# Splitting the query's bias-and-scale between ScalarE and VectorE, and 24 matmuls on the identity at the start, in an 8-core attention-and-FFN kernel

## The chip, the cores and the metric

The kernel runs on all 8 cores of one Trainium2 chip (two dies of four cores). Each core has its own 4 of the 32 sequences, and there is no traffic between cores. The metric is the device time of one launch in microseconds, that of the slowest core. Profiles are of one execution; times inside them are microseconds from the start of the slowest core's span, which is core 2 here.

## The reference

Input x is 32 x 2048 x 1024. Two blocks follow each other, each with a layer norm before it, a layer norm behind it and a residual:

```python
k, v, q = x @ Wk.T + bk, x @ Wv.T + bv, x @ Wq.T + bq
def step(state, (k_t, v_t, q_t)):
    out_t = state @ q_t
    return DECAY * state + LR * outer(v_t, k_t), out_t
attn = scan(step) @ Wo.T + bo
ffn = (silu(x @ wg.T) * (x @ wu.T)) @ wd.T
x = x + layernorm(attn(layernorm(x)))
x = x + layernorm(ffn(layernorm(x)))
```

M (the width of q, k, v) is 128, the hidden width of the FFN 3072, and the FFN's weights are integers times 1/127.

## The kernel before, in words

**Tiles.** A core's 4 sequences are two groups of 2 (`GPB`), and a sequence of 2048 is 16 chunks of 128 (`C`). A tile is one chunk of both sequences of a group, 256 tokens, so a core has 32 tiles, numbered 0 to 31. Inside a chunk the scan is done as masked matmuls, and between chunks the state goes on in `stf` and `stb`.

**Two halves of a tile.** `build_A` lists the attention half A of a tile as some 140 steps (each a small function that emits one instruction or a short group): load X, row statistics by ScalarE (L259, L263), an inverse square root in 17 tiny VectorE operations (L228 to L240), the normalized `xhat` (L313), its transposes on TensorE (L322, L326), the projections q, k, v (L335), their bias (q: L343 on VectorE, with the decay `lamq` multiplied in; k and v: L347 and L351 on ScalarE), transposes of k and v (L355, L358), `khat` and `vtm` (L362, L365), and then for each of the two sequences the scores (L371), the mask (L374), the outputs (L380, L383), the new state (L389, L395 to L399), the output projection (L407, L411), its layer norm and residual (L247 to L250, L421, L426), and a second `xhat` for the FFN (L437). PSUM banks 4 and 5 alone serve all of A, so many of its steps wait for the reader of the step before in the same bank.

`emit_F` is the FFN half F. It transposes `xhat` (L509, L512), and then loops over 24 slices j of 128 hidden units: eight matmuls for the gate into bank 2 (L534), Silu by ScalarE (L539), eight matmuls for the up projection into bank 3 (L545), four of the down projection of slice j-1 (L524), and the product `hT` by VectorE (L554), which also frees bank 3 for the next slice. The epilogue of a tile (copies L567, layer norm, L582, L586, store) is queued and done in the next tile's F.

**What sets the order.** All engines' queues are written out by one Python pass: A of tile t+1 is drained from the queue `AQ` into F of tile t. In each slice j from 1 to 20, three steps of `AQ` are emitted behind Silu, two behind the down projection, and then, behind `hT` and up to four entries of the epilogue queue `EPI_REST`, three more:

```python
                if 1 <= j < NJ - 3:
                    drain(AQ, 3)
...
                if j > 0:
                    emit_down(j - 1)
                if 1 <= j < NJ - 3:
                    drain(AQ, 2)
...
                drain(EPI_REST, 4)
                if 1 <= j < NJ - 3:
                    drain(AQ, 3)
```

That is eight steps a slice, counted and not timed. In slice 6 the step L343 is the last of the two behind the down projection; in the same slice the four epilogue entries are a small product (L288) and the two residuals of the tile before (L582, L586 four times each). `Plan.emit` records what each step reads and writes, and puts semaphore waits in front of it; each engine then runs its own list in order.

**Start.** The weights are loaded once, by 9 small DMAs and 72 of the FFN's weights (L213 to L217) on the GpSimd queue, while tile 0 runs. A of tile 0 has no F beside it.

Of the kernel before, what the change touches and what calls it, by code (L numbers as in the profile page):

```python
# [10 lines left out]
AF = mybir.ActivationFunctionType  # L11
ALU = mybir.AluOpType
# [4 lines left out]
GPB = 2  # L17
NGRP = BPC // GPB
C = 128
# [90 lines left out]
def _build(nch=S // C):  # L110
# [26 lines left out]
    with es:  # L137
# [12 lines left out]
        qt = sbuf("qt", [128, GPB * C], BF16)  # L150
# [13 lines left out]
        identb = sbuf("identb", [128, 128], BF16)  # L164
        lamq = sbuf("lamq", [128, GPB * C], BF16)
# [3 lines left out]
        bq_s = sbuf("bq_s", [M, 1], F32)  # L169
# [13 lines left out]
        bank = [psum(f"pb{i}", [128, 512], F32) for i in range(8)]  # L183
        bankbf = [b[:].bitcast(BF16) for b in bank]

        P = Plan()
# [23 lines left out]
        for j in range(NJ):  # L210
# [5 lines left out]
                wu_sb[:, j * 1024:(j + 1) * 1024].rearrange("p (dc h) -> p dc h", dc=ND), s), writes=(("wu", j),))  # L216
            P.emit("pool", lambda E, j=j: E.dma_start(wd_sb[:, j * 1024:(j + 1) * 1024], wdb[j]), writes=(("wd", j),))  # L217

        def rsqrt_step_list(pt, cols, eps):
            u, t_, i_, r_ = uu[pt], tt[pt], ui[pt], rr[pt]  # L220
            lo, hi = cols.start, cols.stop
            ku, kt_, ki = ("uu", pt, lo), ("tt", pt, lo), ("ui", pt, lo)
            vsrc = agg[pt][:, 2 * lo + 1: 2 * hi: 2]
            vkeys = tuple(("agg", pt, b) for b in range(lo, hi))
            cs = slice(lo, hi)
            y = i_[:, cs].bitcast(F32)
            steps = [
                lambda: P.emit("dve", lambda E: E.tensor_scalar(u[:, cs], vsrc, eps, None, ALU.add), reads=vkeys, writes=(ku,)),  # L228
                lambda: P.emit("dve", lambda E: E.tensor_copy(t_[:, cs], u[:, cs].bitcast(I32)), reads=(ku,), writes=(kt_,)),
                lambda: P.emit("dve", lambda E: E.tensor_scalar(t_[:, cs], t_[:, cs], -0.5, MAGIC, ALU.mult, ALU.add), reads=(kt_,), writes=(kt_,)),  # L230
                lambda: P.emit("dve", lambda E: E.tensor_copy(i_[:, cs], t_[:, cs]), reads=(kt_,), writes=(ki,)),
            ]
            for _ in range(3):
                steps += [
                    lambda: P.emit("dve", lambda E: E.tensor_mul(t_[:, cs], y, y), reads=(ki,), writes=(kt_,)),  # L235
                    lambda: P.emit("dve", lambda E: E.tensor_mul(t_[:, cs], t_[:, cs], u[:, cs]), reads=(kt_, ku), writes=(kt_,)),  # L236
                    lambda: P.emit("dve", lambda E: E.tensor_scalar(t_[:, cs], t_[:, cs], -0.5, 1.5, ALU.mult, ALU.add), reads=(kt_,), writes=(kt_,)),  # L237
                    lambda: P.emit("dve", lambda E: E.tensor_mul(y, y, t_[:, cs]), reads=(ki, kt_), writes=(ki,)),  # L238
                ]
            steps.append(lambda: P.emit("dve", lambda E: E.tensor_copy(r_[:, cs], y), reads=(ki,),  # L240
                                        writes=tuple(("rr", pt, b) for b in range(lo, hi))))
            return steps
# [49 lines left out]
        def build_A(ti, g, cidx):  # L292
            par = ti % 3
            Xc = X[par]
            A = []

            def xk(lb):
                return ("X", par, lb)
# [3 lines left out]
            for lb in range(GPB):  # L302
# [3 lines left out]
                    writes=(xk(lb),)))  # L306
            for lb in range(GPB):
                A += stats_act(0, lb, [Xc[:, lb * D:lb * D + 512], Xc[:, lb * D + 512:lb * D + 1024]],
                               [(xk(lb),), (xk(lb),)], x1T[:, 0:512], ("x1T", 0, 0))
            A += rsqrt_step_list(0, slice(0, GPB), 1e-5)  # L310
            A.append(("PRO_BARRIER", ti - 1))
            for lb in range(GPB):
# [3 lines left out]
                    reads=(xk(lb), ("agg", 0, lb), ("aggm", 0, lb), ("rr", 0, lb)), writes=(("xhat", lb),)))  # L316
            for lb in range(GPB):
                bk_ = 4 + lb

                def trs(lb=lb, bk_=bk_):  # L320
# [8 lines left out]
                    reads=(("bank", bk_),), writes=tuple(("x1T", dc, lb) for dc in range(ND))))  # L329
            x1keys = tuple(("x1T", dc, lb) for dc in range(ND) for lb in range(GPB))  # L330

            def proj(wsb, wkey, bnk):
                def f():
                    for dc in range(ND):
                        mm(lambda E, dc=dc: E.matmul(  # L335
                            bank[bnk][:, 0:GPB * C], wsb[:, dc * 128:(dc + 1) * 128],
                            x1T[:, dc * GPB * C:(dc + 1) * GPB * C],
                            start=dc == 0, stop=dc == ND - 1, skip_group_check=True),
                            reads=(wkey,) + x1keys, wbank=bnk, inc=1 if dc == ND - 1 else 0)
                return f  # L340

            A.append(proj(wq_sb, ("wq",), 4))
            A.append(lambda: P.emit("dve", lambda E: E.scalar_tensor_tensor(  # L343
                qt[:], bank[4][:, 0:GPB * C], bq_s[:], lamq[:], ALU.add, ALU.mult),
                reads=(("bank", 4), ("bq",), ("lamq",)), writes=(("qt",),)))
            A.append(proj(wk_sb, ("wk",), 5))
            A.append(lambda: P.emit("act", lambda E: E.activation(  # L347
                kt[:], bank[5][:, 0:GPB * C], AF.Identity, bias=bk_s[:]),
                reads=(("bank", 5), ("bk",)), writes=(("kt",),)))
# [3 lines left out]
                reads=(("bank", 4), ("bv",)), writes=(("vt",),)))  # L353
            for lb in range(GPB):
                A.append(lambda lb=lb: P.emit("pe", lambda E: E.transpose(  # L355
                    bankbf[5][:, lb * 128:(lb + 1) * 128], kt[:, lb * 128:(lb + 1) * 128], identb[:]),
                    reads=(("kt",), ("ident",)), writes=(("bank", 5),)))
                A.append(lambda lb=lb: P.emit("pe", lambda E: E.transpose(  # L358
                    bankbf[4][:, lb * 128:(lb + 1) * 128], vt[:, lb * 128:(lb + 1) * 128], identb[:]),
                    reads=(("vt",), ("ident",)), writes=(("bank", 4),)))  # L360
            for lb in range(GPB):
                A.append(lambda lb=lb: P.emit("dve", lambda E: E.tensor_scalar(  # L362
                    khat[:, lb * 128:(lb + 1) * 128], bankbf[5][:, lb * 128:(lb + 1) * 128], lamk[:], None, ALU.mult),
                    reads=(("bank", 5), ("lamk",)), writes=(("khat", lb),)))
                A.append(lambda lb=lb: P.emit("act", lambda E: E.activation(  # L365
                    vtm[:, lb * 128:(lb + 1) * 128], bankbf[4][:, lb * 128:(lb + 1) * 128], AF.Identity),
                    reads=(("bank", 4),), writes=(("vtm", lb),)))
            for lb in range(GPB):
# [4 lines left out]
                    reads=(("kt",), ("qt",)), writes=(("bank", 5),)))  # L373
                A.append(lambda lb=lb, bs=bs: P.emit("dve", lambda E: E.tensor_tensor(  # L374
                    pwt[:, bs], bank[5][:, 0:128], wmt[:], ALU.mult),
                    reads=(("bank", 5), ("wmt",)), writes=(("pwt", lb),)))

                def omm(lb=lb, gb=gb, bs=bs):
# [12 lines left out]
                    reads=(("khat", lb), ("vtm", lb)), writes=(("bank", 5),)))  # L391
# [10 lines left out]
            for lb in range(GPB):  # L402
# [12 lines left out]
                A.append(y1mm)  # L415
                A += bn_from(1, lb, [bank[4][:], bank[5][:]], [(("bank", 4),), (("bank", 5),)])
                A += rsqrt_step_list(1, slice(lb, lb + 1), 1e-5)
                A.append(mr_step(1, lb))

                def apply2(lb=lb):  # L420
# [4 lines left out]
                    for dh in (0, 1):  # L425
# [7 lines left out]
                A += bn_from(2, lb, [Xc[:, lb * D:lb * D + 512], Xc[:, lb * D + 512:lb * D + 1024]],  # L433
                             [(xk(lb),), (xk(lb),)])
            A += rsqrt_step_list(2, slice(0, GPB), 1e-5)
            for lb in range(GPB):
                A.append(lambda lb=lb: P.emit("dve", lambda E: E.tensor_scalar(  # L437
                    xhat[lb][:], Xc[:, lb * D:(lb + 1) * D],
                    agg[2][:, 2 * lb:2 * lb + 1], rr[2][:, lb:lb + 1], ALU.subtract, ALU.mult),
                    reads=(xk(lb), ("agg", 2, lb), ("aggm", 2, lb), ("rr", 2, lb)),  # L440
                    writes=(("xhat", lb),)))
# [154 lines left out]

        tiles = [(g, c) for c in range(nch) for g in range(NGRP)]
        AQ.extend(build_A(0, *tiles[0]))
        for ti, (g, c) in enumerate(tiles):
            if ti + 1 < len(tiles):  # L600
                AQ.extend(build_A(ti + 1, *tiles[ti + 1]))
            emit_F(ti, g, c)
# [126 lines left out]
```

How the kernel before makes its waits and increments, by code:

```python
        def replay(E, ename):  # L650
            for item in P.ops[ename]:
                if item[0] == "d":
                    E.drain()
                    continue
                if item[0] == "w":
                    E.wait_ge(sems[item[1]], item[2])
                else:
                    _, build, tag = item
                    ins = build(E)
                    if tag is not None:
                        kind, s_ = tag
                        ins.then_inc(sems[s_], 16 if kind == "dma" else 1)
```

## Time and profile before

| | us |
|---|---|
| median of two timed runs | 2770.34 (2769.81 to 2770.88) |
| the profiled execution | 2771.03 |
| its span on the slowest core, core 2 | 2769.5 (the other cores 2756.2 to 2769.3) |
| TensorE busy with matmuls, core 2 | 2398.8 (87%) |
| VectorE busy | 1620.3 (59%) |
| ScalarE busy | 592.6 (21%) |

The profile's page says of one execution how long each engine was busy; the windows say it for stretches of the span, with the clock granted to TensorE as a share of its full speed; the waits say for which instruction an engine sat idle; the timeline lists instructions in order of time, merged where one line repeats (x8). The duration of a merged row runs to the end of its last instruction; since matmuls are pipelined, the next row can start before that. Line numbers are those of the kernel before.

### The profile page before, as it was taken

The numbers are of one execution on the slowest core, as the hardware profiler recorded it, in microseconds if no ns is written. First come the engines' busy times: TensorE is split into PE (matmuls) and PEld (weight loads), VectorE is DVE, ScalarE is ACT, GpSimd is POOL, SyncE is SP. The second block draws the span as 40 slices with busy tenths as digits, with TensorE's granted clock in tenths as the row PEclk, the third lists the DMA queues.
The fourth block names the chain that finished last, engine by engine and source line by source line (L and its number), as shares of the span: only waits on it lengthen the run. The fifth ranks groups of instructions, "written<-read, shape, count | busy, mean of one in ns | idle before, by whom it ended". The sixth has DMA issues, their size and how long they took to land.

```text
span 2769.5 us, 53233 instructions; the slowest of 8 cores (2756.2 to 2769.5 us)
## 1 busy us (share of the span) xinstructions
PE 2398.8 (87%) x17792; PEld 1699.6 (61%) x17792; DVE 1620.3 (59%) x5570; ACT 592.6 (21%) x1601; POOL 63.6 (2%) x85
## 2 busy tenths in 40 slices
PE   1878988988889889889889888889898898888897
PEld 0556666666666666666666666666666666666665
DVE  4546566555565556665565665565665565655653
ACT  1222212222122222122222122221122221222211
POOL 4410000000000000000000000000000000000000
PEclk7999999999999999999999999999999999999999
DMA  9960001000000000000000000000000000000000
GB/s 145 137 83 5 31 32 31 31 16 17 31 31 32 32 1 32 31 32 32 31 1 32 31 32 31 26 7 31 32 32 31 1 32 32 31 32 32 1 16 31
DMA packets 76413, 90.59 MB, mean 33 GB/s; under 512 B 56432, under 2 KB 56560, under 8 KB 76144
## 3 DMA queue, kind: packets, MB, share of 16 engines
q0 software_dynamic: 57136, 20.06, 6.9%
q1 hardware_dynamic: 19008, 67.12, 6.9%
q8 instruction: 147, 2.41, 0.4%
q14 instruction: 122, 1.00, 0.1%
HBM read 73.67 MB, written 33.55 MB: 39 GB/s over the span
## 4 chain that ended last, share of the span: by engine, by line
PE 49%; DVE 23%; issue 9%; DVEq 6%; DMA 5%; ACT 5%; ACTq 2%; POOL 0%; POOLq 0%
PE pb L534 14%; PE pb L545 14%; PE pb L524 13%; DVEq L653 6%; DVE hT L554 4%; DVE X L426 3%; DMA wu_sb<-wub 3%; PE pb L335 3%; ACT x1T L259 2%; DVE ui L238 2%; ACTq L653 2%; ACT x1T L263 2%; DVE tt L235 2%; PE pb L322 2%; DVE X L421 2%
## 5 line engine op out<-in xcount | busy, mean ns | idle before, releaser
L545 PE MATMUL pb<-x3T,wu_sb 128*128 128x256 bf16 x6144 | 816.0, 277 | 93.4 <-DVE hT L554 81.8
L534 PE MATMUL pb<-x3T,wg_sb 128*128 128x256 bf16 x6144 | 828.8, 280 | 55.5 <-DVE x3T L512 34.9
L524 PE MATMUL pb<-wd_sb,hT 128*128 128x512 bf16 x3072 | 800.1, 385 | 0.0
L534 PEld LDWEIGHTS pb<-x3T,wg_sb 128*128 128x128 bf16 x6144 | 601.1, 100 | 278.7 <-issue 103.7
L545 PEld LDWEIGHTS pb<-x3T,wu_sb 128*128 128x128 bf16 x6144 | 593.0, 99 | 206.7 <-issue 131.2
L539 ACT ACTIVATE hT<-pb 128x256 bf16<-128x256 f32 x768 | 293.8, 383 | 1817.0 <-PE pb L534 1692.1
L554 DVE TENSOR_TENSOR hT<-hT,pb 128x256 bf16<-128x256 bf16 x768 | 321.3, 418 | 491.8 <-PE pb L545 483.4
L524 PEld LDWEIGHTS pb<-wd_sb,hT 128*128 128x128 bf16 x3072 | 303.2, 99 | 214.8 <-issue 19.1
L322 PE MATMUL pb<-identb,xhat 128*128 128x128 bf16 x512 | 54.6, 271 | 112.0 <-DVE xhat L313 112.0
L322 PEld LDWEIGHTS pb<-identb,xhat 128*128 128x128 bf16 x512 | 45.5, 125 | 129.7 <-issue 126.4
L426 DVE SCALAR_TENSOR_TENSOR X<-pb,rr,X 128x512 f32<-128x512 f32 x128 | 96.0, 750 | 10.8 <-issue 0.4
L235 DVE TENSOR_TENSOR tt<-ui 128x2 f32<-128x2 f32 (+1 forms) x480 | 76.8, 160 | 40.5 <-issue 3.1
L238 DVE TENSOR_TENSOR ui<-ui,tt 128x2 f32<-128x2 f32 (+1 forms) x480 | 76.9, 160 | 38.2 <-issue 2.9
L237 DVE TENSOR_SCALAR tt<-tt 128x2 f32<-128x2 f32 (+1 forms) x480 | 77.7, 162 | 34.4 <-issue 4.7
L236 DVE TENSOR_TENSOR tt<-tt,uu 128x2 f32<-128x2 f32 (+1 forms) x480 | 74.1, 160 | 35.4 <-issue 2.1
L247 DVE BATCH_NORM_STATS2 bn_A<-X 128x6 f32<-128x512 f32 x128 | 85.2, 688 | 5.3
L263 ACT ACTIVATE x1T<-X 128x512 bf16<-128x512 f32 x128 | 80.6, 630 | 10.6 <-issue 0.4
L247 DVE BATCH_NORM_STATS2 bn_B<-pb 128x6 f32<-128x512 f32 x128 | 81.9, 681 | 1.3 <-PE pb L411 1.3
L259 ACT ACTIVATE x1T<-X 128x512 bf16<-128x512 f32 x128 | 80.4, 628 | 8.8 <-DMA X<-x 1.7
L326 DVE COPY x1T<-pb 128x512 int32<-128x512 int32 x64 | 44.2, 691 | 55.8 <-PE pb L322 53.7
L512 DVE COPY x3T<-pb 128x512 int32<-128x512 int32 x64 | 41.3, 686 | 55.0 <-PE pb L509 55.0
L407 PE MATMUL pb<-wo_sb,ot 128*128 128x512 bf16 x128 | 49.1, 384 | 25.9 <-DVE X L426 21.1
(78 smaller groups left out, 1395.1 us busy)
## 6 DMA issues: line engine op xcount, KB each, us to landing
X<-x SPq DMA_DIRECT2D x64, 512.0 KB, 4.0
out<-X SPq DMA_DIRECT2D x64, 512.0 KB, 2.9
wg_sb<-wgb POOLq DMA_DIRECT2D x24, 256.0 KB, 13.7
wu_sb<-wub POOLq DMA_DIRECT2D x24, 256.0 KB, 14.7
wd_sb<-wdb POOLq DMA_DIRECT2D x24, 256.0 KB, 14.7
wq_sb<-wqT POOLq DMA_DIRECT2D x1, 256.0 KB, 10.6
wk_sb<-wkT POOLq DMA_DIRECT2D x1, 256.0 KB, 19.4
wv_sb<-wvT POOLq DMA_DIRECT2D x1, 256.0 KB, 23.1
```

Source lines behind the costliest of these rows:

```text
L238: lambda: P.emit("dve", lambda E: E.tensor_mul(y, y, t_[:, cs]), reads=(ki, kt_), writes=(ki,)),
L247: steps.append(lambda hh=hh: P.emit("dve", lambda E: E.bn_stats(bn6[pt][:, lb * 12 + hh * 6: lb * 12 + hh * 6 + 6], src_halves[hh]), reads ...
L259: steps.append(lambda hh=hh: P.emit("act", lambda E: E.activation(trash_ap, src_halves[hh], AF.Identity, accum_out=sx[:, lb * 4 + hh: lb * ...
L263: steps.append(lambda hh=hh: P.emit("act", lambda E: E.activation(trash_ap, src_halves[hh], AF.Square, accum_out=sx[:, lb * 4 + 2 + hh: lb ...
L322: P.emit("pe", lambda E, dc=dc, lb=lb, bk_=bk_: E.transpose(bankbf[bk_][:, dc * 128:(dc + 1) * 128], xhat[lb][:, dc * 128:(dc + 1) * 128], ...
L426: P.emit("dve", lambda E, dh=dh: E.scalar_tensor_tensor(Xc[:, lb * D + dh * 512: lb * D + (dh + 1) * 512], bank[4 + dh][:], rr[1][:, lb:lb ...
L524: mm(lambda E, j=j, jp=jp, lb=lb, dh=dh, dbk=dbk: E.matmul(bank[dbk][:], hT[:, jp * 256 + lb * 128: jp * 256 + (lb + 1) * 128], wd_sb[:, j ...
L534: mm(lambda E, j=j, dc=dc: E.matmul(bank[2][:, 0:256], wg_sb[:, j * 1024 + dc * 128: j * 1024 + (dc + 1) * 128], x3T[:, dc * 256:(dc + 1) ...
L539: P.emit("act", lambda E, jp=jp: E.activation(hT[:, jp * 256:(jp + 1) * 256], bank[2][:, 0:256], AF.Silu, scale=1.0 / 127.0), reads=(("ban ...
L545: mm(lambda E, j=j, dc=dc: E.matmul(bank[3][:, 0:256], wu_sb[:, j * 1024 + dc * 128: j * 1024 + (dc + 1) * 128], x3T[:, dc * 256:(dc + 1) ...
L554: P.emit("dve", lambda E, jp=jp: E.tensor_tensor(hT[:, jp * 256:(jp + 1) * 256], hT[:, jp * 256:(jp + 1) * 256], bank[3][:, 0:256], ALU.mult),
L653: E.drain()
```

## The change

Two edits. Ahead of everything else on TensorE's list stand 24 matmuls of the identity with itself into bank 0, whose result nobody reads; they wait for the load of the identity. And the step L343, by which VectorE read q out of PSUM, added the bias and multiplied by `lamq`, becomes two steps: ScalarE adds the bias on the way out of PSUM, and VectorE multiplies the copy in SBUF.

```diff
+        for w_ in range(24):
+            P.emit("pe", lambda E: E.matmul(bank[0][:, 0:128], identb[:], identb[:],
+                                            start=True, stop=True, skip_group_check=True),
+                   reads=(("ident",),), writes=(("bank", 0),), inc=1 if w_ == 23 else 0)
...
             A.append(proj(wq_sb, ("wq",), 4))
-            A.append(lambda: P.emit("dve", lambda E: E.scalar_tensor_tensor(
-                qt[:], bank[4][:, 0:GPB * C], bq_s[:], lamq[:], ALU.add, ALU.mult),
-                reads=(("bank", 4), ("bq",), ("lamq",)), writes=(("qt",),)))
+            A.append(lambda: P.emit("act", lambda E: E.activation(
+                qt[:], bank[4][:, 0:GPB * C], AF.Identity, bias=bq_s[:]),
+                reads=(("bank", 4), ("bq",)), writes=(("qt",),)))
+            A.append(lambda: P.emit("dve", lambda E: E.tensor_tensor(
+                qt[:], qt[:], lamq[:], ALU.mult),
+                reads=(("qt",), ("lamq",)), writes=(("qt",),)))
             A.append(proj(wk_sb, ("wk",), 5))
```

Since `AQ` is drained by counted steps, every step of A behind q now comes one place later, and in each slice the step at a border changes its side. In the lists below the line numbers of the changed kernel are 5 (above its L343) or 8 (below) higher than those of the kernel before.

First place, TensorE's list in slices 6 to 8 of tile 0's F, from the q projection on (`wq_sb`, `wk_sb`, `wv_sb` are the projections, `wg_sb` the gate, `wu_sb` the up, `wd_sb` the down projection; `identb,kt` and `identb,vt` the transposes of k and v). Before:

```order
L335 MATMUL pb<-x1T,wq_sb 128x256 x8
L335 MATMUL pb<-x1T,wk_sb 128x256 x8
L335 MATMUL pb<-x1T,wv_sb 128x256 x8
L534 MATMUL pb<-x3T,wg_sb 128x256 x8
L355 MATMUL pb<-identb,kt 128x128
L358 MATMUL pb<-identb,vt 128x128
L545 MATMUL pb<-x3T,wu_sb 128x256 x8
L524 MATMUL pb<-wd_sb,hT 128x512 x4
L355 MATMUL pb<-identb,kt 128x128
L358 MATMUL pb<-identb,vt 128x128
L534 MATMUL pb<-x3T,wg_sb 128x256 x8
```

The same place in the changed kernel:

```order
L340 MATMUL pb<-x1T,wq_sb 128x256 x8
L340 MATMUL pb<-x1T,wk_sb 128x256 x8
L542 MATMUL pb<-x3T,wg_sb 128x256 x8
L340 MATMUL pb<-x1T,wv_sb 128x256 x8
L363 MATMUL pb<-identb,kt 128x128
L553 MATMUL pb<-x3T,wu_sb 128x256 x8
L532 MATMUL pb<-wd_sb,hT 128x512 x4
L366 MATMUL pb<-identb,vt 128x128
L363 MATMUL pb<-identb,kt 128x128
L366 MATMUL pb<-identb,vt 128x128
L542 MATMUL pb<-x3T,wg_sb 128x256 x8
```

The v projection has moved behind the gate matmuls of slice 7, and the first transpose of v behind the up and down projections, which now stand between it and its own projection.

Second place, TensorE's list in slices 8 and 9 (`qt,kt` are the scores, `pwt,vtm` and `qt,stb` the outputs, `vtm,khat` the update of the state). Before:

```order
L380 MATMUL pb<-pwt,vtm 128x128
L383 MATMUL pb<-qt,stb 128x128
L389 MATMUL pb<-vtm,khat 128x128
L371 MATMUL pb<-qt,kt 128x128
L534 MATMUL pb<-x3T,wg_sb 128x256 x8
L380 MATMUL pb<-pwt,vtm 128x128
```

In the changed kernel:

```order
L388 MATMUL pb<-pwt,vtm 128x128
L391 MATMUL pb<-qt,stb 128x128
L397 MATMUL pb<-vtm,khat 128x128
L542 MATMUL pb<-x3T,wg_sb 128x256 x8
L379 MATMUL pb<-qt,kt 128x128
L388 MATMUL pb<-pwt,vtm 128x128
```

The second sequence's scores have moved behind the gate matmuls of slice 9, directly ahead of the outputs that need them.

Third place, VectorE's list in slices 6 to 9 of tile 0's F (in all later tiles the epilogue's L288, L582 and L586 stand behind the first `hT` of each list). Before:

```order
L343 SCALAR_TENSOR_TENSOR qt<-pb,bq_s,lamq 128x256
L554 TENSOR_TENSOR hT<-hT,pb 128x256 x2
L362 TENSOR_SCALAR khat<-pb,lamk 128x128 x2
L374 TENSOR_TENSOR pwt<-pb,wmt 128x128
L554 TENSOR_TENSOR hT<-hT,pb 128x256
L395 TENSOR_SCALAR stf<-stf 128x128
L397 TENSOR_TENSOR stf<-stf,pb 128x128
L399 CAST stb<-stf 128x128
L374 TENSOR_TENSOR pwt<-pb,wmt 128x128
```

In the changed kernel:

```order
L562 TENSOR_TENSOR hT<-hT,pb 128x256
L351 TENSOR_TENSOR qt<-qt,lamq 128x256
L562 TENSOR_TENSOR hT<-hT,pb 128x256
L370 TENSOR_SCALAR khat<-pb,lamk 128x128 x2
L382 TENSOR_TENSOR pwt<-pb,wmt 128x128
L562 TENSOR_TENSOR hT<-hT,pb 128x256
L403 TENSOR_SCALAR stf<-stf 128x128
L405 TENSOR_TENSOR stf<-stf,pb 128x128
L407 CAST stb<-stf 128x128
L382 TENSOR_TENSOR pwt<-pb,wmt 128x128
L562 TENSOR_TENSOR hT<-hT,pb 128x256
```

The product of slice 6 has moved ahead of q, and the product of slice 9 ahead of the second sequence's state update, which begins with the next L403.

## Rows read from the trace of the kernel before

**Rows 1.** Windows over three tiles, from one L509 to the next: busy time by engine, granted clock.
```profile
69.23:169.62 100.39, 80.87 (x556) 53.98 (x557) 42.99 (x142) 16.77 (x47) 35.88 (x45) 0.93 1.26 133
...
503.55:587.98 84.43, 75.43 (x558) 53.20 (x557) 50.53 (x174) 18.46 (x51) 0.00 (x0) 0.96 0.08 26
...
1010.17:1094.00 83.83, 73.99 (x557) 52.63 (x556) 50.46 (x174) 18.45 (x51) 0.00 (x0) 0.98 0.07 26
```

**Rows 2.** Waits of TensorE in tiles 1 to 30: total us, times, longest.
```profile
PE pb L322 <- DVE xhat L313: 81.1, 30, 3.0
PE pb L545 <- DVE hT L554: 80.6, 69, 2.5
...
PE pb L358 <- ACT vt L351: 29.7, 30, 1.0
PE pb L371 <- DVE stf L397: 16.3, 30, 0.6
```

**Rows 3.** Timeline of TensorE in one tile: start, duration, instruction, idle time before it.
```profile
1033.80 1.91 PE L545 MATMUL pb<-x3T,wu_sb 128*128 128x256 bf16 x8
...
1040.11 0.22 PE L355 MATMUL pb<-identb,kt 128*128 128x128 bf16 x1
1041.31 0.22 PE L358 MATMUL pb<-identb,vt 128*128 128x128 bf16 x1 [0.99 <-ACT vt L351]
1041.59 1.03 PE L545 MATMUL pb<-x3T,wu_sb 128*128 128x256 bf16 x8
...
1046.21 0.22 PE L389 MATMUL pb<-vtm,khat 128*128 128x128 bf16 x1
1046.97 0.22 PE L371 MATMUL pb<-qt,kt 128*128 128x128 bf16 x1 [0.54 <-DVE stf L397]
1047.03 1.03 PE L534 MATMUL pb<-x3T,wg_sb 128*128 128x256 bf16 x8
...
1049.75 0.22 PE L389 MATMUL pb<-vtm,khat 128*128 128x128 bf16 x1
...
1052.01 1.04 PE L545 MATMUL pb<-x3T,wu_sb 128*128 128x256 bf16 x8
...
1075.10 1.03 PE L545 MATMUL pb<-x3T,wu_sb 128*128 128x256 bf16 x8 [2.18 <-DVE hT L554]
```

**Rows 4.** Timeline of VectorE in the same tile.
```profile
1037.73 0.48 DVE L343 SCALAR_TENSOR_TENSOR qt<-pb,bq_s,lamq 128x256 bf16<-128x256 f32 x1 [2.92 <-PE pb L335]
1038.13 0.41 DVE L554 TENSOR_TENSOR hT<-hT,pb 128x256 bf16<-128x256 bf16 x1
...
1043.06 0.41 DVE L554 TENSOR_TENSOR hT<-hT,pb 128x256 bf16<-128x256 bf16 x1
...
1050.07 0.29 DVE L397 TENSOR_TENSOR stf<-stf,pb 128x128 f32<-128x128 f32 x1 [2.35 <-PE pb L389]
...
1050.59 0.41 DVE L554 TENSOR_TENSOR hT<-hT,pb 128x256 bf16<-128x256 bf16 x1
1050.92 1.29 DVE L247 BATCH_NORM_STATS2 bn_B<-pb 128x6 f32<-128x512 f32 x2
...
1053.42 0.42 DVE L554 TENSOR_TENSOR hT<-hT,pb 128x256 bf16<-128x256 bf16 x1
...
1074.36 0.17 DVE L231 CAST ui<-tt 128x2 int32<-128x2 f32 x1
1074.53 0.42 DVE L554 TENSOR_TENSOR hT<-hT,pb 128x256 bf16<-128x256 bf16 x1
```

**Rows 5.** Timeline of ScalarE in the same tile: the bias of k.
```profile
1038.58 0.47 ACT L347 ACTIVATE kt<-pb,bk_s 128x256 bf16<-128x256 f32 x1 [4.89 <-PE pb L335]
```

**Rows 6.** Timeline of TensorE at the start, in A of tile 0.
```profile
29.08 1.87 PE L322 MATMUL pb<-identb,xhat 128*128 128x128 bf16 x16 [29.08 <-DVE xhat L313]
...
38.41 0.22 PE L371 MATMUL pb<-qt,kt 128*128 128x128 bf16 x1 [0.74 <-DVE khat L362]
39.34 0.27 PE L380 MATMUL pb<-pwt,vtm 128*128 128x128 bf16 x1 [0.72 <-DVE pwt L374]
```

**Rows 7.** Waits of TensorE from 69.23 to 169.62, in F of tile 0.
```profile
PE pb L545 <- DMA wu_sb<-wub: 8.1, 8, 2.0
```

**Rows 8.** Timeline of TensorE in tile 3, behind the same wait as the last of rows 3.
```profile
400.58 1.47 PE L545 MATMUL pb<-x3T,wu_sb 128*128 128x256 bf16 x8 [2.17 <-DVE hT L554]
```

## The prediction

> **What bounds the kernel now.** I read the windows first, cut at each tile's first L509. Tile 0 takes 100.39 us and the 30 tiles behind it 82.7 to 84.8, all alike; [rows 1] show two. In such a tile TensorE is busy for 74 to 75 us and VectorE for 50.5, so TensorE leads, and the 9 us in which it stands still are what an edit of the order can reach. The waits name them [rows 2]: in each tile about 2.7 us before L322 for `xhat`, 2.7 us before L545 for `hT`, 1.0 before L358 for ScalarE's `vt`, and 0.54 before L371 for the state update. Last I read the timelines of one tile on TensorE and VectorE side by side [rows 3, 4]. They show who leads where. Up to about 1050 TensorE runs its list and VectorE waits for it (L397 waited 2.35 us). From L247 at 1050.92 on VectorE has hardly a gap: it works through the two layer norms of A, the products `hT` stand in between, and at 1075.10 TensorE has waited 2.18 us for one of them. So a tile's length is TensorE's list up to L247, then VectorE's up to the product at 1074.53 (and on to that of slice 18), then TensorE's again. An edit counts in full only if it brings forward both L247 and the products behind it.
>
> The granted clock is the third thing. Of the 30 tiles, 16 read 0.96 and last 84.47 us on average, 14 read 0.98 and last 83.27 (my means over the 30 windows; [rows 1] have one of each). What differs is a second stretch at the low level, 1.2 GHz: in tile 3 the eight matmuls behind the 2.17 us wait took 1.47 us [rows 8], in the tile of rows 3 they took 1.03 behind a wait of 2.18. Such a stretch costs 84.47 - 83.27 = 1.2 us.
>
> **The 24 matmuls at the start.** They are paid before L322, which starts at 29.08 and runs 16 matmuls of the same width in 1.87 us [rows 6]. Twenty-four take 24/16 x 1.87 = 2.8 us at most beyond that start, and nothing if the identity lands early enough. What hides them is F of tile 0: it waits 8.1 us for the up weights alone [rows 7], which come at the pace of their own queue whatever TensorE does. I take 0; without that cover it would be up to +2.8, once in the program.
>
> The Trainium skill ("TensorE: Matmul & The Clock Gate", section on the HAM clock gate) says that the array starts at its low clock and that activity releases it, which speaks for these matmuls: L322 and the projections behind it would run faster. By that rule the start would gain at most what the 24 cost, and the same weights would swallow the gain; the sum is 0 by either.
>
> **Splitting q: the instructions themselves.** ScalarE gets one copy like L347, 0.47 us, in a place where it had been idle for 4.89 us [rows 5]; q's projection is done when L343 starts today, 1037.73 [rows 4], so the copy ends about 1038.2, and the bias of k, which comes next, starts at 1038.58 as before. VectorE loses 0.48 us (L343) and gets a product of two SBUF tiles of 256 columns. The trace has none; from above it is bounded by L343's 0.48, from below by the 0.16 to 0.17 of the tiny operations (L231), and I take 0.42, the nearest row by shape (`hT`) [rows 4]. Its place hides it. Before, the product of slice 6 stood behind q and started at 1038.13, though the up matmuls that it reads were done at 1033.80 + 1.91 = 1035.71 [rows 3]. Now it stands ahead of q and can start 2.3 us earlier, and so can the block of residuals behind it that held the next product back until 1043.06. That block then ends about 1040.8; the new product follows, ends about 1041.2, and the next `hT` needs up matmuls that end about then. If that head start failed, 0.42 us x 30 = 13 us would come on the path.
>
> **Splitting q: what moves behind it**, in one tile:
> - L358 now has eight up and four down matmuls between itself and the projection of v, 1.7 us, more than its wait of 0.99. From L355 at 1040.11 to L545 at 1041.59 the two transposes took 1.48 us; without a wait a small matmul takes 0.06 (1046.97 to 1047.03), so two take 0.12. Gain 1.36.
> - L371 of the second sequence now stands behind eight gate matmuls, 0.87 us, and no longer waits for L397. From 1046.21 to 1047.03 it was 0.82, it becomes 0.12. Gain 0.70.
> - But L371 now stands directly ahead of L380, with the mask L374 on VectorE between them. Tile 0's A runs in just that order and shows the price: 38.41 to 39.34, 0.93 us, of which 0.06 is the matmul [rows 6]. Loss 0.87.
>
> Together TensorE reaches its up matmuls at 1052.01 by 1.36 + 0.70 - 0.87 = 1.19 us earlier. On VectorE L397 follows L389 and moves with it, and L247 no longer has `hT` (1050.59 to 1050.92, 0.33) ahead of it: 1.19 + 0.33 = 1.52 earlier. The next `hT`, at 1053.42, came 0.37 after the end of its up matmuls (1052.01 + 1.04); about 0.1 of that stays as the hand-over (L389 ends 1049.97, L397 starts 1050.07), so it comes 1.19 + 0.27 = 1.46 earlier. From there to 1074.53 VectorE has as many operations as before between the products, so TensorE's long wait ends 1.46 earlier. One operation that stood ahead of that product (L231, 0.17) now stands behind it, which leaves 1.29 for the product of slice 18, where TensorE catches up in the tiles without a second low stretch. Between 1.29 and 1.46 I take 1.3 us a tile.
>
> It counts in tiles 1 to 30; tile 0 waits for weights, and F of tile 31 has no A beside it. 30 x 1.3 = 39 us. From the profiled execution, 2771.03, that leaves 2732.0; the median of the timed runs is 0.7 below that execution, so the number holds for either. For its own range I take 0.9 to 1.8 us a tile, 2717 to 2744.
>
> **Rivals.**
> (a) The second low stretch comes in every tile. TensorE gains a little more than VectorE before the long wait, so the wait grows to about 2.4 us; rows 3 and 8 show that at 2.2 it is a toss-up. 14 more tiles x 1.2 = 17 us, 2749. Against it: 0.2 us more is little beside a wait that today goes either way. The same page of the Trainium skill (section "HAM oscillation") describes this, idle stretches that bring the low clock back again and again; this trace agrees in that 16 of 30 tiles have the second stretch.
> (b) The second low stretch goes away, because the idle time is split (a short wait should appear about slice 14, where TensorE is now ahead of the product): 16 x 1.2 = 19 us less, 2713, faster by 2.1%.
> (c) VectorE's long stretch is not brought forward, and the tile stays as it is, because what fell away before L358 and L371 turns up as a wait elsewhere ahead of L247: 2771.
> (d) Slower: the block of residuals holds the new product back. If the product of slice 6 cannot start earlier, q is ready only after 1043.06 + 0.42, and khat, the scores, the mask and L247 each come 0.42 later; with the new round trip of 0.87 and none of the 2.06 gained that is 1.3 us a tile, 30 x 1.3 = 39, 2810, slower by 1.4%. It would pass 2% from 1.85 us a tile on. Against it: rows 3 have the up matmuls done 2.4 us before that product started.
> That the change does not do what it says concerns the 24 matmuls: they may well warm TensorE, but with tile 0 waiting for weights nothing of it is seen; that is in the forecast.
>
> **How the numbers follow.** Forecast 0.62, (a) 0.13, (b) 0.12, (c) 0.09, (d) 0.04. Two per cent of 2770 is 55 us, about what a measurement of this kernel can tell from no change. Faster by more needs 1.85 us a tile: most of (b) and the forecast's upper edge, 0.13. Slower by more: 0.02, the far side of (d). The rest, 0.85, lies within 2%. The range from 2711 to 2756 holds the forecast with its bounds, (b) and (a), and leaves out (c) and (d).
>
> **What would show it.** In the profile of the changed kernel the waits of L358 for `vt` and of L371 for `stf` are gone (29.7 and 16.3 us before), a wait of L380 for L374 of about 0.7 us in each of 30 tiles is new, the one of L545 for `hT` stays near 2.2 to 2.4 at its longest, and ScalarE's copy of q sits in idle time. Tiles in the windows last 82.0 to 83.2, still split by clock. Tile 0 stays at about 100 us between its L509 and the next, a little less if its start comes later. I am wrong if the wait for L313 before L322 changes, if the clock's share in the tiles moves by more than 0.01, or if `khat` waits for the residuals.

## The result, and the profile after

The changed kernel takes 2719.21 us in the median of 12 runs, against 2772.98 of 10 runs of the kernel before that were made beside them. Executions in which one die was disturbed count in the medians but are left out of every ratio in this document, and of the one trace that shows such an execution, c0_fill_before, only the other die's cores are read. The ratio is 0.9798, 95% interval 0.9784 to 0.9811. It is faster by 2.0%, some 54 to 56 us, where 39 were forecast.

The profiled execution took 2716.28 us. Span and mean granted clock of three of its cores, the fastest and the slowest among them:

```profile
core 1: 2702.7 us, clock 0.972
core 2: 2707.4 us, clock 0.971
core 3: 2714.7 us, clock 0.972
```

From the page, each engine's busy time, and two of the costliest groups (busy time, mean ns of one, idle time before them and what ended it):

```profile
PE 2355.1 (87%) x17816; PEld 1689.4 (62%) x17816; DVE 1620.6 (60%) x5570; ACT 614.4 (23%) x1633; POOL 62.1 (2%) x85
...
L553 PE MATMUL pb<-x3T,wu_sb 128*128 128x256 bf16 x6144 | 801.2, 274 | 124.0 <-DVE hT L562 114.6
...
L327 PE MATMUL pb<-identb,xhat 128*128 128x128 bf16 x512 | 56.3, 277 | 82.0 <-DVE xhat L318 82.0
```

TensorE has 24 matmuls more to do and is busy for 44 us less (2398.8 before, on core 2). The granted clock of the cores has risen: they read 0.971 to 0.973, and 0.960 to 0.966 before. That is the first sign that more than the order has changed.

The windows of tiles, cut as for [rows 1], on the slowest core, core 3 (columns as there):

```profile
68.38:173.79 105.41, 81.83 (x557) 54.84 (x557) 42.14 (x142) 17.47 (x48) 37.13 (x48) 0.90 1.22 130
...
911.84:993.74 81.90, 73.49 (x557) 52.78 (x556) 50.54 (x174) 19.15 (x52) 0.00 (x0) 0.98 0.08 27
...
1321.63:1402.67 81.04, 71.93 (x557) 51.65 (x556) 50.56 (x174) 19.15 (x52) 0.00 (x0) 1.00 0.08 27
```

Before, 16 of core 2's 30 tiles read 0.96 and 14 read 0.98. Now 28 read 0.98, two 1.00, and none 0.96. The waits of TensorE in those tiles (us in total, times, longest):

```profile
PE pb L553 <- DVE hT L562: 113.3, 122, 2.5
PE pb L327 <- DVE xhat L318: 80.5, 30, 3.0
...
PE pb L388 <- ACT hT L547: 18.3, 28, 0.7
```

The waits for `vt` and `stf` of [rows 2] are gone. The one for the product `hT` has grown from 80.6 to 113.3 us, because TensorE is ahead of VectorE in more slices (122 waits, 69 before); its longest is 2.5 us as before.

One tile of the changed kernel, to lay beside [rows 3]:

```profile
932.70 1.01 PE L327 MATMUL pb<-identb,xhat 128*128 128x128 bf16 x8 [2.61 <-DVE xhat L318]
933.50 1.91 PE L542 MATMUL pb<-x3T,wg_sb 128*128 128x256 bf16 x8
...
941.25 0.22 PE L363 MATMUL pb<-identb,kt 128*128 128x128 bf16 x1
...
943.04 0.22 PE L366 MATMUL pb<-identb,vt 128*128 128x128 bf16 x1
...
946.91 0.22 PE L379 MATMUL pb<-qt,kt 128*128 128x128 bf16 x1
947.79 0.22 PE L388 MATMUL pb<-pwt,vtm 128*128 128x128 bf16 x1 [0.66 <-ACT hT L547]
...
951.90 1.04 PE L553 MATMUL pb<-x3T,wu_sb 128*128 128x256 bf16 x8
...
964.51 1.03 PE L553 MATMUL pb<-x3T,wu_sb 128*128 128x256 bf16 x8 [0.72 <-DVE hT L562]
...
974.96 1.03 PE L553 MATMUL pb<-x3T,wu_sb 128*128 128x256 bf16 x8 [2.46 <-DVE hT L562]
```

The last row is the one to look at. Before, eight matmuls behind a wait of 2.17 us took 1.47 [rows 8]; here they wait longer, 2.46 us, and take 1.03. Only the stretch at 1.2 GHz behind the first wait is left (1.91 us for eight at 933.50). VectorE in the same tile, beside [rows 4]:

```profile
937.16 0.42 DVE L562 TENSOR_TENSOR hT<-hT,pb 128x256 bf16<-128x256 bf16 x1 [0.18 <-PE pb L553]
...
942.10 0.28 DVE L351 TENSOR_TENSOR qt<-qt,lamq 128x256 bf16<-128x256 bf16 x1
942.45 0.42 DVE L562 TENSOR_TENSOR hT<-hT,pb 128x256 bf16<-128x256 bf16 x1
943.42 0.48 DVE L370 TENSOR_SCALAR khat<-pb,lamk 128x128 bf16<-128x128 bf16 x2 [0.56 <-PE pb L366]
...
947.24 0.29 DVE L382 TENSOR_TENSOR pwt<-pb,wmt 128x128 bf16<-128x128 f32 x1 [0.33 <-PE pb L379]
...
950.49 1.40 DVE L252 BATCH_NORM_STATS2 bn_B<-pb 128x6 f32<-128x512 f32 x2
...
953.04 0.42 DVE L562 TENSOR_TENSOR hT<-hT,pb 128x256 bf16<-128x256 bf16 x1 [0.18 <-PE pb L553]
...
974.40 0.42 DVE L562 TENSOR_TENSOR hT<-hT,pb 128x256 bf16<-128x256 bf16 x1
```

**Where the 54 us came from.** Windows show a tile's mean clock, so I counted over the 30 tiles behind tile 0 of all eight cores, 240 tiles a kernel, in how many the granted clock fell to 1.2 GHz behind the wait for `xhat` ("first") and behind the wait ahead of slice 17's up matmuls ("second"), and averaged the tiles of each kind:

| tiles (mean us) | before | changed |
|---|---|---|
| neither | 19 (81.85) | 26 (80.86) |
| second only | 16 (82.89) | 13 (81.61) |
| first only | 91 (83.30) | 197 (82.07) |
| both | 114 (84.50) | 4 (83.19) |
| all 240 | 83.73 | 81.93 |

A tile got shorter by 1.80 us, and 30 x 1.80 = 54. Tiles of one kind got shorter by 1.0 to 1.3. Weighted with the kinds that the kernel before had, the changed kernel's tiles would last 82.48: 1.25 us a tile, 38 us in all, are the order's, the term that was forecast. The other 0.55 us, 16 us in all, are second stretches that went, 130 before and 17 now. The division is an estimate: the changed kernel has only four tiles with both stretches to weight with, and with both waits filled (the last experiments) the order alone measures 31 to 32 us. The second wait itself is as long as before: 2.30 us on average before, 2.31 now.

### The profile page after: what moved, and what is told of

Its sections match the earlier page's. It is cut to its first block, busy times and chain, and to the rows that moved or that the text cites. A ratio compares the mean times of both kernels' runs of the same rounds, so it can differ in the third digit from the quotient of the medians.

```text
span 2714.7 us, 53439 instructions; the slowest of 8 cores (2702.7 to 2714.7 us)
## 1 busy us (share of the span) xinstructions
PE 2355.1 (87%) x17816; PEld 1689.4 (62%) x17816; DVE 1620.6 (60%) x5570; ACT 614.4 (23%) x1633; POOL 62.1 (2%) x85
## 4 chain that ended last, share of the span: by engine, by line
PE 45%; DVE 25%; issue 10%; DVEq 7%; DMA 6%; ACT 5%; ACTq 2%; POOL 0%; POOLq 0%
PE pb L542 14%; PE pb L553 13%; PE pb L532 11%; DVEq L661 7%; DVE hT L562 5%; DMA wu_sb<-wub 4%; PE pb L340 3%; DVE ui L243 2%; DVE X L434 2%; ACT x1T L264 2%; DVE tt L241 2%; DVE tt L240 2%; ACTq L661 2%; PE pb L327 2%; ACT x1T L268 2%
## 5 line engine op out<-in xcount | busy, mean ns | idle before, releaser
L553 PE MATMUL pb<-x3T,wu_sb 128*128 128x256 bf16 x6144 | 801.2, 274 | 124.0 <-DVE hT L562 114.6
L532 PE MATMUL pb<-wd_sb,hT 128*128 128x512 bf16 x3072 | 785.8, 380 | 0.0
L553 PEld LDWEIGHTS pb<-x3T,wu_sb 128*128 128x128 bf16 x6144 | 582.7, 98 | 239.9 <-issue 172.8
L268 ACT ACTIVATE x1T<-X 128x512 bf16<-128x512 f32 x128 | 80.6, 630 | 10.9 <-issue 0.7
```

Source lines behind the costliest of these rows:

```text
L268: steps.append(lambda hh=hh: P.emit("act", lambda E: E.activation(trash_ap, src_halves[hh], AF.Square, accum_out=sx[:, lb * 4 + 2 + hh: lb ...
L532: mm(lambda E, j=j, jp=jp, lb=lb, dh=dh, dbk=dbk: E.matmul(bank[dbk][:], hT[:, jp * 256 + lb * 128: jp * 256 + (lb + 1) * 128], wd_sb[:, j ...
L553: mm(lambda E, j=j, dc=dc: E.matmul(bank[3][:, 0:256], wu_sb[:, j * 1024 + dc * 128: j * 1024 + (dc + 1) * 128], x3T[:, dc * 256:(dc + 1) ...
```

## The experiments

Three questions: which edit does it, and by what (the split or the place in the list); why the second stretches went; and whether the low stretches come from the idle time in the two waits.

### One edit at a time

**e1_split_alone**: the changed kernel without its 24 matmuls.

```diff
-        for w_ in range(24):
-            P.emit("pe", lambda E: E.matmul(bank[0][:, 0:128], identb[:], identb[:],
...
```

> The change without the 24 matmuls at the start. Theory A (order of the list: all of the gain is in tiles 1 to 30, and tile 0 waits for weights): as the change, 2717 +- 4 us, second low-clock stretches in as few tiles as with it. Rival W (the warm start sets the clock's pattern for the whole program): the second stretch comes back in about half of the tiles, 14 to 16 x 1.2 = 17 to 19 us more, about 2735.

Measured: median 2718.39 us, ratio to before 0.9783 (0.9737 to 0.9829); tiles of 81.93 us, 14 second stretches. That is the whole gain; no part of it that these runs can tell is the start's.

**e2_start_alone**: the kernel before with the 24 matmuls, q untouched.

```diff
+        for w_ in range(24):
+            P.emit("pe", lambda E: E.matmul(bank[0][:, 0:128], identb[:], identb[:],
...
```

> The kernel before with the 24 matmuls at the start alone. Theory A: as before, 2771 +- 4, with the low stretch behind the long wait of L545 in about half of the tiles. Rival W: those stretches go away, 16 x 1.2 = 19 us less, about 2752.

Measured: 2775.52 us, 0.9979 (0.9926 to 1.0032); tiles of 83.84 us, 137 second stretches. No effect that can be told from none.

**e3_shift_alone**: q stays one VectorE operation, but an empty step behind it moves everything after it by one place, as in the change.

```diff
                 reads=(("bank", 4), ("bq",), ("lamq",)), writes=(("qt",),)))
+            A.append(lambda: None)
             A.append(proj(wk_sb, ("wk",), 5))
```

> The kernel before with an empty step behind q: TensorE's list is that of the change, q stays one operation on VectorE, ahead of the product of slice 6. Theory A (the shift pays only if the product of slice 6 and the residuals come ahead of q): residuals end near 1043 of the old tile, khat and the scores of the first sequence wait some 1.2 us for them, which takes back the 1.2 us that the shift gains: 2760 to 2775. Rival S (the shift alone is the gain): 2715 to 2725.

Measured: 2766.35 us, 0.9962 (0.9942 to 0.9981); tiles of 83.35 us, 97 second stretches. The shift alone brings a fifth of the gain, and most of that by fewer low stretches (183 first and 97 second ones, against 205 and 130): weighted with the kinds of the kernel before, its tiles would last 83.61, only 0.12 us less than 83.73. Its waits and VectorE's timeline say why (core 1):

```profile
PE pb L372 <- DVE khat L363: 27.6, 29, 1.3
```

```profile
950.58 0.48 DVE L343 SCALAR_TENSOR_TENSOR qt<-pb,bq_s,lamq 128x256 bf16<-128x256 f32 x1 [2.38 <-PE pb L335]
950.98 0.41 DVE L555 TENSOR_TENSOR hT<-hT,pb 128x256 bf16<-128x256 bf16 x1
...
955.29 0.69 DVE L587 TENSOR_TENSOR X<-X,ytB 128x512 f32<-128x512 f32 x1
955.90 0.41 DVE L555 TENSOR_TENSOR hT<-hT,pb 128x256 bf16<-128x256 bf16 x1
956.23 0.47 DVE L363 TENSOR_SCALAR khat<-pb,lamk 128x128 bf16<-128x128 bf16 x2
```

q still stands ahead of the product of slice 6 and waits 2.38 us for its projection, the block of residuals starts after it, and `khat` is late: what TensorE saved before the transposes of v it now waits, about 0.95 us a tile, for `khat`.

**e4_split_no_shift**: the whole change, but the product of q and the projection of k are one step, so nothing behind it moves.

```diff
+            projk = proj(wk_sb, ("wk",), 5)
+            def qmul_projk(projk=projk):
+                P.emit("dve", lambda E: E.tensor_tensor(
+                    qt[:], qt[:], lamq[:], ALU.mult),
+                    reads=(("qt",), ("lamq",)), writes=(("qt",),))
+                projk()
+            A.append(qmul_projk)
```

> The change with the product of q and the projection of k emitted as one step, so that nothing behind q is shifted: ScalarE copies q, the product of slice 6 comes ahead of q, TensorE's list is that of before. Theory A: the waits of L358 (29.7 us) and L371 (16.3 us) stay, no wait of the outputs for the mask is new, 2765 to 2775. Rival E (the gain is that ScalarE does the bias and the product of slice 6 comes 2.3 us earlier): 2715 to 2735.

Measured: 2775.10 us, 1.0000 (0.9983 to 1.0018); tiles of 83.85 us, 136 second stretches, and the two waits are back (core 1):

```profile
PE pb L370 <- ACT vt L363: 29.0, 29, 1.3
...
PE pb L383 <- DVE stf L409: 15.7, 29, 0.5
```

So neither half does it alone. Measured from the start of q's projection, over all 240 tiles, e4's product of slice 6 starts 2.18 us earlier than before, but `khat` waits for TensorE's late transposes and starts at 6.95 us (6.98 before); in e3 the transposes are early, but VectorE is late, and `khat` starts at 6.83. With both, it starts at 5.67.

### Why the second stretches went

In tiles with a first stretch, the second wait ended 43.6 us behind the first before the change, and 42.2 us now (means over those tiles). Theory D says that this distance decides. The test puts idle matmuls of the identity, about 0.06 us each, into columns of a bank that nothing reads: between the two waits, where they lengthen distance and tile, or behind the second, where they lengthen the tile alone.

**pad_mid25**, 25 of them between the waits:

```diff
+                    for _ in range(25 if lb == 0 else 0):
+                        mm(lambda E: E.matmul(bank[4][:, 384:512], identb[:], identb[:],
+                                              start=True, stop=True, skip_group_check=True),
+                           reads=(("ident",),), wbank=4, inc=0)
                     mm(lambda E: E.matmul(bank[4][:, 0:128], vtm[:, bs], pwt[:, bs],
```

> The change with 25 idle matmuls of 128 columns a tile (some 1.35 us, 40 us in 30 tiles) between the wait for xhat and the long wait of slice 17, ahead of the first sequence's outputs. The long wait comes as far behind the first as in the kernel before, 43.5 us, with the same length. Theory D (when the long wait comes behind the first one decides the second low stretch): it is back in 40 to 60% of the tiles, 2717 + 40 + 17 = about 2774. Rival I (the second stretch went because the idle time is now split, with a short wait at slice 14): it stays rare, under 15%, 2757.

**pad_late25**, the same 25 in slice 21:

```diff
                     emit_down(j - 1)
+                if j == 21:
+                    for _ in range(25):
+                        mm(lambda E: E.matmul(bank[5][:, 384:512], identb[:], identb[:],
...
```

> The change with the same 25 matmuls a tile in slice 21, behind both waits. The distance of the two waits stays 42.2 us, the tile gets as long as with pad_mid25. Theory D (the distance inside a tile decides): the second stretch stays rare, under 15%, 2757. Rival L (the length of the whole tile decides, where each tile begins): it comes back in 30% or more of the tiles, 2768 to 2776. Rival I: 2757.

**pad_mid8**, eight between the waits: as pad_mid25 with `range(8 if lb == 0 else 0)`.

> As pad_mid25 with 8 matmuls a tile, 0.43 us, 13 us in all; the distance becomes 42.6 us. Theory D: a share between those of 42.2 us (7%) and 43.4 us (40%), some 15 to 25%, 2717 + 13 + 5 = 2735. Rival I: share unchanged, 2730. A share of 40% or more would say that the change sits at a special tile length and not on a slope.

| | ratio to before | first | second | second, of tiles with a first | distance there, us | mean tile, us |
|---|---|---|---|---|---|---|
| before | | 205 | 130 | 114 of 205, 56% | 43.6 | 83.73 |
| changed | 0.9798 | 201 | 17 | 4 of 201, 2% | 42.2 | 81.93 |
| pad_mid8 | 0.9878 (0.982 to 0.9937) | 163 | 41 | 28 of 163, 17% | 42.7 | 82.36 |
| pad_mid25 | 0.9997 (0.997 to 1.0024) | 168 | 140 | 92 of 168, 55% | 43.7 | 83.79 |
| pad_late25 | 0.9855 (0.9837 to 0.9872) | 48 | 20 | 15 of 48, 31% | 42.3 | 82.42 |

Between the waits, 25 matmuls bring the second stretch back, and eight stand in between: as D has it. With their own time the 25 undo the whole gain. Rival I (the idle time is now split by a short wait at slice 14) is out: that wait lasts 0.75 us on average in the changed kernel and in both pads, and the second stretch is back in 140 of 240 tiles. Behind the second wait the same 25 do not bring it back (20 tiles), so the tile's length alone does not do it; a clean test this is not, since the *first* stretch went too, in three tiles of four. That is also why pad_late25 missed by all theories' times, 2737 us for 2757 or 2768 to 2776: 25 x 0.06 x 30 = 45 us of matmuls cost about 0.5 us a tile, 15 us. Two windows of the kinds that make it up (core 2):

```profile
258.48:340.64 82.16, 73.27 (x583) 53.06 (x582) 50.55 (x174) 19.15 (x52) 0.00 (x0) 1.00 0.09 27
340.64:424.43 83.79, 75.00 (x583) 54.14 (x581) 50.55 (x174) 19.15 (x52) 0.00 (x0) 0.98 0.08 26
```

Across the other kernels the distance goes with the share too: e3 has a second stretch in 88 of 183 tiles with a first at 43.4 us, e4 in 135 of 232 at 43.5. But D is not the whole rule. Within the kernel before the distance does not sort the tiles: it is 43.5 us in those with both stretches and 43.6 in those with the first alone. Of the few tiles of pad_late25 that have a first stretch, 31% have a second at a distance of 42.3, where the changed kernel has 2%; and tiles without a first stretch have a second in 16 of 35 before and 13 of 39 after, at distances of 41.9 and 40.6. So moving the wait in time changes its clock, and its length does not explain it; what exactly decides stays open.

### A shorter order that gained nothing

**b1_outputs_later**: the changed kernel with an empty step ahead of the second sequence's outputs, so that they no longer stand directly behind their own scores.

```diff
+                if lb == 1:
+                    A.append(lambda: None)
                 A.append(omm)
```

> The change with one empty step ahead of the second sequence's outputs, so that the up and down matmuls of slice 9 cover the mask on VectorE. Theory A: the wait of 0.66 us a tile before the outputs goes, and the last normalization of A falls behind the product of slice 18, so that this product no longer waits for it (0.36 us a tile): 30 x 1.0 = 30 us less, 2687, if the low stretches stay as they are. Rival V (VectorE's long stretch is the bound and does not start earlier): 2717. If the second low stretch comes back in half of the tiles, 17 us more.

Measured: 2720.08 us, 0.9792 (0.9774 to 0.9809), no faster than the change, where 2687 was expected: a miss. The wait of the outputs did go, and others came in part for it (core 7):

```profile
PE pb L555 <- DVE hT L564: 77.3, 67, 2.5
...
PE pb L417 <- DVE X L436: 23.1, 58, 1.0
PE pb L417 <- ACT ot L397: 13.9, 30, 0.5
```

Tiles with a first stretch alone got shorter by 0.24 us (81.83), 30 x 0.24 = 7 us; but 235 of 240 tiles now have a first stretch, against 201: 34/8 = 4 more in a core at about 1.2 us each, 5 us back. Tiles without any stretch show what the order could be worth (80.04, five tiles, against 80.86).

### The two waits filled

Theory F: the low stretches come from TensorE's idle time in these two waits. Idle matmuls ahead of the first transposes of `xhat` (40) and of slice 17's up matmuls (34) fill both, and no dependency changes. They go into the kernel before, the changed kernel, and b1:

```diff
                 def trs(lb=lb, bk_=bk_):
+                    for _ in range(40 if lb == 0 and ti > 0 else 0):
+                        mm(lambda E: E.matmul(bank[4][:, 384:512], identb[:], identb[:],
...
                     drain(AQ, 3)
+                for _ in range(34 if j == 17 else 0):
+                    mm(lambda E: E.matmul(bank[5][:, 384:512], identb[:], identb[:],
```

> The kernel before with idle matmuls in the two long waits of a tile (40 ahead of the first transposes of xhat, 34 ahead of the up matmuls of slice 17, some 2 us each), which end before what TensorE waits for. Theory F (the low stretches come from the idle time in these two waits): granted clock 0.98 or more, nearly every tile without a low stretch at 81.85 us, 30 x (83.73 - 81.85) = 56 us less, 2715. Rival N (the fall of the clock does not come from these waits): clock about 0.96 as before, 2771 or a little more.

> The change with the same idle matmuls in the same two waits. Theory F: tiles without a low stretch at 80.86 us, 30 x (81.93 - 80.86) = 32 us less, 2685. Its difference from the filled kernel before is then the gain of the order alone: 30 x 1.0 = 30 us. Rival N: 2717.

> b1_outputs_later with the same idle matmuls. Theory F: its 5 tiles without a low stretch lasted 80.04 us, 30 x (81.87 - 80.04) = 55 us less, 2665: the gain of 0.8 us a tile that the empty step brought, and that more low stretches took back, shows. Rival V (the empty step brought nothing): as the filled change, 2685. Rival N: 2718.

| | us | ratio to before | mean tile, us | tiles without a low stretch |
|---|---|---|---|---|
| c0_fill_before | 2710.8 to 2713.7 (three runs) | 0.9778 (0.9759 to 0.9797) | 81.68 | 120 of 120 (cores 0 to 3) |
| c1_fill_change | 2679.83 | 0.966 (0.9641 to 0.9679) | 80.65 | 240 of 240 |
| c2_fill_b1 | 2669.32 | 0.9636 (0.9593 to 0.9679) | 80.22 | 238 of 240 |

In c1 (core 2) the first wait looks like this, and the tile's window reads 1.00, with TensorE busy for 76.08 us:

```profile
917.63 2.40 PE L327 MATMUL pb<-identb 128*128 128x128 bf16 x40
920.41 0.61 PE L331 MATMUL pb<-identb,xhat 128*128 128x128 bf16 x8 [0.39 <-DVE xhat L318]
920.85 1.04 PE L546 MATMUL pb<-x3T,wg_sb 128*128 128x256 bf16 x8
```

```profile
899.53:979.98 80.45, 76.08 (x632) 55.97 (x631) 50.60 (x174) 19.12 (x52) 0.00 (x0) 1.00 0.08 28
```

The wait for `xhat` is as long as before (2.40 us of idle matmuls, then 0.39); the gate matmuls behind it take 1.04 us in place of 1.91. F holds, for all three. And with the clock held up, the three kernels show their orders alone: c0 to c1, the change, is 81.68 - 80.65 = 1.03 us a tile, 2712 - 2680 = 32 us in all; c1 to c2, the step of b1, is 0.43 us a tile, and 10.5 us between the medians. c2 is the fastest kernel of this study, 3.6% below the kernel before.

## Why the prediction was right and where it was wrong

- **The 24 matmuls, taken as 0:** right. They run at 28.64, as soon as the identity has landed, and the transposes of `xhat` start 2.07 us later than in [rows 6], which is another core. On this core the projections behind them take 1.03 us:

```profile
28.64 2.72 PE L220 MATMUL pb<-identb 128*128 128x128 bf16 x24 [28.64 <-DMA identb<-identd]
31.15 1.19 PE L327 MATMUL pb<-identb,xhat 128*128 128x128 bf16 x16
33.44 1.03 PE L340 MATMUL pb<-x1T,wq_sb 128*128 128x256 bf16 x8 [1.09 <-DVE x1T L331]
```

  Not on all: q's first projection takes 1.03 us on four of the eight cores and 1.86 or 1.87 on the other four, as on all eight before. In e2, with the same 24 matmuls, core 1 shows

```profile
34.05 1.86 PE L340 MATMUL pb<-x1T,wq_sb 128*128 128x256 bf16 x8 [0.94 <-DVE x1T L331]
```

  The cover is there: F of tile 0 now waits 9.2 us for up and 10.4 us for gate weights (8.1 for the up weights in [rows 7]). Tile 0 lasts 94.6 to 105.4 us on the eight cores, 100.5 on average, against 98.4 to 102.7 and 100.6 before. e2 measures the edit alone at 0.9979, an interval that holds 1.
- **The product of q, taken as 0.42 us and hidden:** it takes 0.28, and its block moved as forecast (the product of slice 6 starts at 937.16 and the residuals right behind it, before ScalarE's copy of q starts at 938.89). `khat` behind it waits 0.56 us for TensorE, so VectorE has room. Rival (d) is out.
- **Gains 1.36 and 0.70, loss 0.87, 1.19 together on TensorE:** right. From the first transpose of k to slice 10's up matmuls it was 1052.01 - 1040.11 = 11.90 us [rows 3] and is 951.90 - 941.25 = 10.65: 1.25 us less in these two tiles, 1.15 in the mean of all 240. The new round trip is 947.79 - 946.91 = 0.88 us. The profile names Silu as what ended that wait; the mask ended 0.08 us before Silu, and tile 0's A, without any Silu, has the same wait for the mask [rows 6], so the two can't be told apart here.
- **VectorE 1.52 earlier at L247, 1.46 at the product of slice 10, 1.29 to 1.46 at the long wait:** measured from the same transpose of k, 10.81 before and 9.24 now (1.57), 13.31 and 11.79 (1.52), and for TensorE's start behind the long wait 34.99 and 33.71 (1.28). Means over all 240 tiles, from the start of q's projection, give the same: 1.52, 1.50 and 1.26. Rival (c) is out: e3 and e4 are the cases in which it would have been right, and the change needs both halves to escape it.
- **1.3 us x 30 = 39 us:** 1.25 x 30 = 38 at the mix of stretches that the kernel before had, and 1.03 x 30 = 31 between the two filled kernels: somewhat too large. The filled kernels show where: at slice 17 the change is 1.28 us ahead, but the wait ahead of slice 19's up matmuls, for the product of slice 18, grew from 0.21 to 0.44 us on average, and about a quarter of a us is lost again there.
- **The step that failed: that the low stretches stay as they are.** The forecast took their number as given. It weighed "The second low stretch comes in every tile" at 0.13 and "goes away" at 0.12, by how long the wait would be, and took no part of either into the sum. Second stretches fell from 130 tiles to 17 while the wait stayed at 2.31 us on average. That is rival (b) nearly whole, at 16 us for the 19 it was priced at, on top of the order's gain; 39 + 16 = 55 is what was measured. That 2719 still lies inside the forecast's own 2717 to 2744 is luck: that range stood for the order alone, which by itself would have given about 2735. Its own sign of being wrong did appear: the clock in core 2's tiles was 0.969 on average (16 at 0.96, 14 at 0.98) and is 0.981 in core 3's now, more than 0.01 apart. Rival (b)'s reason was not the right one either: the short wait at slice 14 came (0.72 us at 964.51), but it took nothing from the long one, and in pad_mid25 the second stretch is back with that wait still there. Rival (a)'s reason fell too: the wait's length did not change, and where it comes in time did, as pad_mid8 and pad_mid25 show. The Trainium skill ("TensorE: Matmul & The Clock Gate", section "HAM oscillation") describes waits, for DMA, that bring the low clock back in every round. The traces agree for the first wait, here for `xhat` (205 of 240 tiles before), and for the second they show that an equal wait, in its round, can go either way.

## What to carry to other kernels

A list that is drained by counted steps ties every later instruction to the number of steps ahead of it: splitting one operation moved two waits, and it paid only because the same split took an operation out of the other engine's way. When a wait of a few us recurs every tile, read the clock behind it as a cost of its own (here 1.2 us a time, 42 times a core) and don't assume that its number stays as it is when the tile gets shorter. Where such a wait can't be removed, fill it with matmuls that nobody reads, sized a little below the wait, before tuning the order further: without them b1 gained nothing, with them 10 us.

## What the runs showed of the hardware that was not expected

- Waits of the same length (2.30 and 2.31 us) were followed by a stretch at 1.2 GHz in 54% of the tiles of one kernel and 7% of the other.
- Kernels with different orders settled at nearly the same tile: 81.93 us for the change and 81.87 for b1, with an order shorter by 0.2 to 0.8 us. The traces' clock records show how evenly: where two neighbouring tiles both have a first stretch, the later tile's began 81.92 us after the earlier tile's, in 157 of 158 such pairs in the changed kernel and in all 227 in b1. A tile with such a stretch lasted on average about as long as the stretches lie apart (82.07 and 81.83), so a shorter order did not show. A cost was partly taken up as well: tiles without a stretch are 1.14 us longer in pad_late25 than in the changed kernel (82.00 and 80.86), but the mean tile only 0.49. With the waits filled, b1's saving showed.
- 74 idle matmuls a tile, 4.4 us of TensorE's time, made every kernel faster, the one before by 2.2%.
